# Weights loaded early and in pieces, and five picked fields in every tile but the first

## What was changed

Tiles 4, 8 and 12 pick five fields where they picked four, so that the kernel has 437 gathers instead of 440 and 75 picks instead of 72. `w1` and `w2` are loaded in nine pieces, each after a number of transposed pairs, instead of in two transfers. A buffer of its own (`room`) takes `w1_last`, whose eight pieces are loaded in tiles 2 to 9; it is shared with the staging of the picked tables at the start. The row numbers are added up in place in `ids`, without a buffer `rows`. The waits on the weights count the pieces.

```diff
-PICKED = [0] + 3 * [5, 5, 5, 4] + 3 * [5]
+PICKED = [0] + 15 * [5]
...
+CONSTS = NJ + 4 + 3
...
+W1_AT = [14, 16, 18, 20, 22]
+W2_AT = [15, 17, 19, 21]
+W1_LAST_FROM = 2
...
-        rows = sb("rows", [P, NG], I32)
...
-        stage = sb("stage", [P, 2, VT // 2 * D])
-        rest = sb("rest", [P, VT // 2 * D])
+        room = sb("room", [P, NJP * H1])
...
-        flat_parts = parts[:, :, :, :, :].rearrange("p i f v d -> p (i f v d)").bitcast(F32)
-        w1_last_sb = flat_parts[:, 0:NJP * H1].rearrange("p (j n) -> p j n", j=NJP)
+        stage = room[:, 0:VT * D].rearrange("p (i n) -> p i n", i=2)
+        rest = room[:, VT * D:VT * D + VT // 2 * D]
+        w1_last_sb = room[:, :].rearrange("p (j n) -> p j n", j=NJP)
...
-            sp.dma_start(w1_sb[:, :, :], w1).then_inc(consts_loaded, 16)
-            sp.dma_start(w2_sb[:, :, :], w2.rearrange("(k p) n -> p k n", p=P)).then_inc(consts_loaded, 16)
+            sp.dma_start(want[:, 0, :, :], picked_ids[2:3, :].broadcast_to([P, K * P])).then_inc(want_loaded[0], 16)
+            for q in range(min(W1_AT + W2_AT), max(W1_AT + W2_AT) + 1):
+                sp.wait_ge(transposed, q)
+                if q in W1_AT:
+                    j = W1_AT.index(q)
+                    sp.dma_start(w1_sb[:, j, :], w1[:, j, :]).then_inc(consts_loaded, 16)
+                if q in W2_AT:
+                    k = W2_AT.index(q)
+                    sp.dma_start(w2_sb[:, k, :], w2[k * P:(k + 1) * P, :]).then_inc(consts_loaded, 16)
...
             for t in range(NT - 2):
-                if t + 2 < NT:
-                    if t > 0:
-                        sp.wait_ge(hot_made, picks_until(t))
+                if 0 < t < NT - 2:
+                    sp.wait_ge(hot_made, picks_until(t))
...
-            sp.wait_ge(picked_out, len(pick_order))
-            sp.dma_start(w1_last_sb, w1_last).then_inc(last_loaded, 16)
+                if t == W1_LAST_FROM:
+                    sp.wait_ge(high_kept, 2 * K)
+                    sp.wait_ge(middle_kept, 2 * K)
+                    sp.wait_ge(low_kept, 2 * K)
+                if W1_LAST_FROM <= t < W1_LAST_FROM + NJP:
+                    j = t - W1_LAST_FROM
+                    sp.dma_start(w1_last_sb[:, j, :], w1_last[:, j, :]).then_inc(last_loaded, 16)
...
-                    in_offset=bass.IndirectOffsetOnAxis(ap=rows[:, g:g + 1], axis=0),
+                    in_offset=bass.IndirectOffsetOnAxis(ap=ids[:, g:g + 1], axis=0),
...
-                        pe.wait_ge(consts_loaded, 80)
+                        pe.wait_ge(consts_loaded, 16 * CONSTS)
...
-                    pe.wait_ge(last_loaded, 32)
+                    pe.wait_ge(last_loaded, 16 * (NJP + 1))
```

More of the change, by code:

```diff
@@ L562, in _ @@
             dve.wait_ge(first_ids_loaded, 16)
-            nc.vector.tensor_tensor(rows[:, 0:STARTS[1]], ids[:, 0:STARTS[1]], base[:, 0:STARTS[1]], ALU.add).then_inc(rows_ready, 1)
+            nc.vector.tensor_tensor(ids[:, 0:STARTS[1]], ids[:, 0:STARTS[1]], base[:, 0:STARTS[1]], ALU.add).then_inc(rows_ready, 1)
             nc.vector.memset(wide[0:Q, :, 0, :], 0.0).then_inc(wide_zeroed, 1)
             dve.wait_ge(ids_loaded, 32)
-            nc.vector.tensor_tensor(rows[:, STARTS[1]:], ids[:, STARTS[1]:], base[:, STARTS[1]:],
+            nc.vector.tensor_tensor(ids[:, STARTS[1]:], ids[:, STARTS[1]:], base[:, STARTS[1]:],
                                     ALU.add).then_inc(rows_ready, 1)
@@ L626, in relu1 @@
                 if t == 0:
-                    act.wait_ge(consts_loaded, 80)
+                    act.wait_ge(consts_loaded, 16 * CONSTS)
                 for b in range(KH):
```

## The program it belongs to

```python
e = jnp.stack([tbl_0[ids[:, 0]], ..., tbl_31[ids[:, 31]]], axis=1)   # 2048 x 32 x 256
z = _L0_rec_ref(e)                   # dot products of all pairs of fields, 2048 x 496
h = jnp.concatenate([z, dense_ctx], axis=1)                          # 2048 x 512
h = jnp.maximum(h @ W_top1 + b_top1, 0.0)                            # 512 x 512
h = jnp.maximum(h @ W_top2 + b_top2, 0.0)                            # 512 x 256
y = h @ W_top3                                                       # 256 x 1
```

## Where the time went without the edit

| what | before |
|---|---|
| median of three runs | 588.36 us (586.17 to 588.77) |
| the profiled execution | 588.79 us, span 587.0 us |
| PE (TensorE matmul) busy | 541.9 us, 92% |
| POOL (GpSimd, issues the gathers) busy | 421.3 us, 72% |
| DVE (VectorE) busy | 310.2 us, 53% |
| ACT (ScalarE) busy | 273.5 us, 47% |
| chain that ended last | PE 82%, POOL 9%, issue 6%, DMA 2%, ACT 1% |

### Its profile

How to read it: one execution, slowest core, us unless ns; L and a number is a source line. 1 busy time by engine, 2 the same in 40 slices (tenths; PEclk the granted TensorE clock), 3 DMA queues, 4 the chain that set the end, 5 groups by cost and what they waited for, 6 DMA issues and landing times.

```text
span 587.0 us, 30022 instructions
## 1 busy us (share of the span) xinstructions
PE 541.9 (92%) x13536; PEld 502.8 (86%) x13536; DVE 310.2 (53%) x1064; ACT 273.5 (47%) x636; POOL 421.3 (72%) x447
## 2 busy tenths in 40 slices
PE   1768799999999899999999999999999989999797
PEld 1667699999989799998998989999989979998697
DVE  2987645536465544646365364655366364652431
ACT  2675436254454524545363445546253453625352
POOL 6777777777777777777777777777777777777700
PEclk9798899999999999999999999999999999999899
DMA  6786433434443343433434343443434344337300
GB/s 185 241 282 202 121 107 111 124 106 123 112 117 111 110 122 106 125 110 110 119 111 123 105 126 109 117 114 110 122 106 126 108 111 119 109 109 251 110 13 1
DMA packets 27619, 72.56 MB, mean 124 GB/s; under 512 B 8622, under 2 KB 11610, under 8 KB 27236
## 3 DMA queue, kind: packets, MB, share of 16 engines
q0 software_dynamic: 21120, 57.70, 34.2%
q1 hardware_dynamic: 6084, 12.71, 7.1%
q10 hardware_dynamic: 288, 0.23, 0.1%
HBM read 69.89 MB, written 0.01 MB: 119 GB/s over the span
## 4 chain that ended last, share of the span: by engine, by line
PE 82%; POOL 9%; issue 6%; DMA 2%; ACT 1%; DVE 0%
PE pick_ps L415 31%; PE gram_ps L398 16%; PE tr_ps L377 15%; PE mlp_ps L430 10%; POOL emb L363 9%; PE mlp_ps L454 4%; PE mlp_ps L446 2%; PE mlp_ps L461 1%; DMA emb<-tables,rows 1%; PE tr_ps L446 1%; ACT xt L272 0%; ACT h L629 0%; DMA base<-table_base 0%; DVE wide L297 0%; ACT wide L297 0%
## 5 line engine op out<-in xcount | busy, mean ns | idle before, releaser
L363 POOL DMA_INDIRECT emb<-tables,rows x440 | 420.5, 956 | 135.5 <-issue 128.6
L415 PE MATMUL pick_ps<-hot,parts 128*128 128x128 bf16 x3456 | 210.9, 222 | 3.8 <-DVE hot L535 3.7
L415 PEld LDWEIGHTS pick_ps<-hot,parts 128*128 128x128 bf16 x3456 | 199.1, 99 | 7.3 <-issue 4.2
L272 DVE COPY xt<-tr_ps 128x512 f32<-128x512 f32 (+1 forms) x128 | 81.7, 653 | 163.2 <-PE tr_ps L377 162.6
L377 PE MATMUL tr_ps<-ident,emb 128*128 128x128 f32 x880 | 129.7, 280 | 30.9 <-issue 17.2
L535 DVE TENSOR_SCALAR hot<-want,row_of 128x128 bf16<-128x128 uint16 x576 | 101.6, 273 | 84.1 <-PE pick_ps L415 83.6
L377 PEld LDWEIGHTS tr_ps<-ident,emb 128*128 128x128 f32 x880 | 98.2, 143 | 36.3 <-issue 32.6
L616 ACT COPY xt<-pick_ps 128x256 f32<-128x256 f32 x72 | 44.3, 615 | 174.1 <-PE pick_ps L415 173.5
L398 PEld LDWEIGHTS gram_ps<-xt 128*32 128x32 f32 x8192 | 94.3, 110 | 34.6 <-issue 29.7
L398 PE MATMUL gram_ps<-xt 128*32 128x32 f32 x8192 | 114.5, 200 | 7.1 <-issue 4.0
L272 ACT COPY xt<-tr_ps 128x512 f32<-128x512 f32 (+1 forms) x128 | 79.6, 642 | 82.6 <-PE tr_ps L377 81.1
(11 more groups left out here) (35 smaller groups left out, 127.2 us busy)
## 6 DMA issues: line engine op xcount, KB each, us to landing
emb<-tables,rows POOLq DMA_INDIRECT x440
stage<-picked SPq DMA_DIRECT2D x10, 512.0 KB, 3.9
want<-picked_ids SPq DMA_DIRECT2D x15, 160.0 KB
parts<-w_last SPq DMA_DIRECT2D x1, 2048.0 KB, 8.6
w_sb<-w SPq DMA_DIRECT2D x1, 1280.0 KB
w_sb<-w SPq DMA_DIRECT2D x1, 512.0 KB
dots<-low SPq DMA_DIRECT2D x14, 30.0 KB
out<-y SPq DMA_DIRECT2D x16, 0.5 KB
```

What stands on the lines that cost most here:

```text
L272: return copy(here.rearrange("p h s (a f) -> p a h s f", f=nf), src)
L363: nc.gpsimd.indirect_dma_start(out=emb[:, g % RING, :], out_offset=None, in_=tables, in_offset=bass.IndirectOffsetOnAxis(ap=rows[:, g:g + ...
L415: last = nc.tensor.matmul(pick_ps[:, h, :], parts[:, i, f, v, h * P:(h + 1) * P], hot[:, n % 2, v, :], start=(v == 0 and i == 0), stop=(v ...
```

## On the chip

The edit cost 0.87% of the run time.

| what | before | after |
|---|---|---|
| median of nine runs | 588.1 us (586.17 to 589.1) | 592.93 us (591.05 to 594.94) |
| ratio | | 1.0087, 95% interval 1.0073 to 1.0101 |
| span of the profiled execution | 587.0 us | 592.6 us |
| PE busy | 541.9 us, 92% | 552.4 us, 93% |
| POOL busy | 421.3 us, 72% | 418.0 us, 71% |

The account below looks back on a forecast made before the run. The prediction took the gathers to set the pace until 470 us, then TensorE alone. Gains of 3.7 us (gathers) and 1 (load), less 2 (picks), made 2.7: 588.36 - 2.7 = 585.7 us, range 581.5 to 589.5.

Parts of the forecast that it names:

- the stream of gathers was the pace before: Until 470 us, TensorE still catches up with GpSimd's gathers, 1.25 us each; TensorE has 5.9 us to spare between 150 and 450.
- the stream becomes 3.7 us shorter: GpSimd's stream of gathers: three fewer at 1.25 us each, so it ends 3.7 us sooner.
- the term of 2 us for the delay by the three picks: TensorE, 150 to 450 us: two added picks need 5.3 us, 3.4 are left; 2 us of delay reaches the end.
- the chain behind a gather's landing at 475 us as TensorE alone: End of the kernel: the chain goes back to a gather's landing, given as 470 us; from there TensorE alone.
- Their gain was set at 1 us: Near 533 us: moving the last tiles' 2 MB weight load away saves one idle microsecond; early weights in pieces count nothing.
- The rival named in the forecast: TensorE bounds from the first pick on; picks cost nearly 7.9 us, about 595 us; slower by over 0.5% had 0.13.

## Afterwards

### Why the prediction was wrong

The forecast was 2.7 us of gain, and the kernel lost 4.8 us: it moved the other way and lies above the range.

*The main cause.* With five picks in every tile TensorE sets the pace instead of the gathers. The network's second layer runs once in each tile at a fixed place in TensorE's order, so its starts time the tiles: from tile 0 to tile 12 TensorE took 34.4 us for each on the mean (413.1 / 12), where 27 gathers need 27 x 1.25 = 33.8 us. The shorter stream of gathers brings nothing any more, and the picks cost their time. With only the list of picks changed the kernel took 593.42 us, 0.72% more than before; with the same list and two thirds of the matmuls of every pick left out it took 582.21 us, against 588.21 us for the old list with the same lighter picks. So the list is a gain where TensorE has time and a loss where it has none. With two thirds of the matmuls left out of only the three added picks, and all gathers, copies and their order kept, the changed kernel fell to 582.93 us. The last gather was issued by 553.4 us in this kernel as in the changed one; the second layer of tile 13 began 11.7 us ahead of that with the three lighter picks, and 4.2 us in the changed kernel.

TensorE's pace takes away the gain that was forecast. That the kernel loses on top of it needs a second thing, a wait for a copy in the last tile (below): with that copy alone moved ahead the changed kernel took 587.87 us, as much as the kernel before.

*What holds.* That the stream of gathers was the pace before: with two thirds of the matmuls left out of all picks the old kernel took 588.21 us, a ratio of 0.9992 (0.9971 to 1.0012). That the stream becomes 3.7 us shorter: 437 gathers at 1.25 us; the last of them was issued by 553.4 us, before by 557.6.

*The step that failed.* It is the term of 2 us for the delay by the three picks. It set 5.3 us of picks against 3.4 us of TensorE's idle time in 300 us, and let only the rest of 2 us through, so that 3.7 less 2 would be gained. From the second layer of tile 0 to that of tile 12 the kernel lost 2.7 us (410.5 us before, 413.1 after): the term was 3.7 + 2.7 = 6.4 us, near the whole 7.9 us of busy time that the picks add. With the copy in the last tile moved, which leaves TensorE's work in these tiles as it is, they took 411.0 us in the profiled execution; by that the term was 4.2 us. In both it is more than twice the 2 us. The idle time was no reserve that any later work could draw on. Of the 6.4 us that the transposes waited between 90 and 520 us in the kernel before, by the timeline 3.1 lie between 162 and 203 us and 2.3 between 440 and 481 us, behind the first and the third of the three tiles in which only four picks were made, and these are the tiles that the change filled. The trace of before had it: the second layer ran 34.5 us apart over a tile with five picks, more than the gathers need, and 32.1 us apart over the next one, with four. With tiles of 34.5 us alone TensorE falls behind; before, every fourth tile let it catch up.

The busy share could not tell it. Between 150 and 450 us TensorE is busy for 298.1 of 300 us in the changed kernel, which is paced by TensorE, and for 297.6 in the kernel with the three lighter picks, which runs at the pace of its gathers. The Trainium skill says on its page "Trainium Kernel Development and Optimization", section Performance Expectations, that matmul busy time is a bad metric for how close a kernel is to its roofline, because matmuls are pipelined. These two rows agree that it tells little; that pipelining is the reason no run here shows.

*What the forecast did not have.* The three gathers shift the pairs of gathers in the last tile by one. By that the copy of a pair of transposes goes from ScalarE to VectorE, ahead of the copy of the output y that TensorE needs: 2.6 us of waiting. Behind it TensorE's granted clock is 0.50, and 16 matmuls take 3.75 us. With the copy of y moved ahead in VectorE's queue the wait is gone, the clock is 1.00, and the 16 matmuls take 2.02 us; the changed kernel then took 587.87 us, as much as the kernel before (ratio 1.0011, 0.9992 to 1.0030). The low clock is no new cost against the kernel before: there TensorE waited 1.7 us for a copy of ScalarE instead and paused for 1.92 us in the series of dot products in which the changed kernel pauses for 2.13, its clock fell to 0.50 too, and the same 16 matmuls took 3.64 us. The forecast had read the chain behind a gather's landing at 475 us as TensorE alone, but ScalarE's copies stand in it from 547.8 to 550.7 us and VectorE's from 571.3 to 573.5. Nor does the wait for y make the loss by itself: it is 2.6 us with the three lighter picks too, in 582.93 us.

Each of the two causes taken away gives back the loss, so their shares can't be added. Of the 5.6 us between the two profiled executions 2.7 lie in the twelve tiles, 2.2 behind the second layer of tile 13, and 1.0 ahead of that of tile 0. This last one is not explained by the change: with the copy of y moved, where the work up to there is the same, this layer began at 97.5 us, in the changed kernel at 99.1, before at 98.1.

*The loads.* Their gain was set at 1 us. With the list of picks left as before the loads alone gained 2.0 us (586.55 us beside 588.54), but in the whole change hardly any of it is left (593.42 us with the picks alone, 592.93 with both). For about 1 us of it the trace has a reason: while the 2 MB land, from 535 to 545 us, TensorE idles for 1.1 us in the kernel before, and for none with the picks alone, where it lags behind. The rest is not explained.

*The rival named in the forecast* was that TensorE is the bound, with about 595 us. Its effect came, with 592.93 us, but its ground, that TensorE was the bound from the first pick on in the old kernel too, falls with the 588.21 us of the lighter picks on the old list; TensorE became the bound only with the change.

*Open.* The three lighter picks gave 10.0 us for 5.4 us of matmuls (they took 1.00 us each in the chain, where a full pick took 2.79). In the profiled executions 7.6 us lie in the twelve tiles and 3.8 behind the second layer of tile 13; why it is more than 5.4 is not shown. What makes the pauses that the profile calls issue, such as the 2.13 us inside a series of matmuls, was not tried. Behind 549 us the changed kernel has three of them inside such series, and they stand 126 and 378 = 3 x 126 matmuls apart, at equal distances in the program. The page lists a DMA queue for instructions (108 packets, 1.77 MB); whether TensorE waits for one of these packets no run shows. Nor were the copy of y and fewer matmuls tried together.

### What to carry to other kernels

Where two engines run neck and neck, compare what each needs for one period of the schedule, period by period: an engine that is slower in most periods and catches up in a few has no spare time, and the periods in which it catches up are not free room. Moving work from the engine that sets the pace to one that needs nearly as long for a period may only change which of the two sets it: here from the gathers, which need 33.8 us a tile, to TensorE, which needs 34.4. And a change in the number of work items can shift which engine's queue holds a copy that another engine waits for: look at the last period, where no later work hides it.

### What the runs showed of the hardware

Less work for TensorE went with a lower clock, not a higher one. With two thirds of the matmuls of every pick left out its granted clock between 150 and 450 us was 0.95 with the old list and 0.92 with the new one, where the full picks had 1.00; TensorE then waited 75.6 and 72.0 us at the transposes between 90 and 520 us, where it had waited 6.4 and none.

In the tail of the changed kernel a pause of 2.13 us and then the wait for y, with 1.6 of 3 us busy from 556 to 559 and 1.0 of 3 us from 559 to 562, went with a clock of 0.73 and then 0.50; the 16 matmuls took 3.75 us there, and 2.02 us at a clock of 1.00 in the kernel with the copy of y moved ahead, 3.75 - 2.02 = 1.7 us less. The kernel before shows the same: TensorE was busy for 1.75 of 4 us from 549 to 553 and for 1.5 of 3 us from 553 to 556, its clock was 0.58 and then, from 556 to 559, 0.50, and the 16 matmuls took 3.64 us. The Trainium skill, on its page "TensorE: Matmul & The Clock Gate", section What's actually happening, knows two states of that clock, 1.2 GHz for an idle array and 2.4 GHz for a busy one; the 0.50 and 1.00 of these rows agree, and the values between them are then means of stretches with both.

The gathers kept their rhythm of 1.25 us each while the 2 MB landed: in the kernel before GpSimd was busy for 7.56 of 10 us from 535 to 545 us, at 293 GB/s, and for 113.46 of 150 us from 300 to 450, at 115 GB/s, the same share.
